# Attention scores in four row groups of the array, with the softmax's steps spread anew over the engines

## The edit

The key blocks now hold two heads per group of 32 rows, in a quarter of the columns, and the scores are made by eight matmuls of 32 rows and 154 columns each: four row groups, two halves of the heads, each group into a bank of its own. The value sums and the logits lie in the free ends of the same four banks. ScalarE copies all 1,232 scores to SBUF; VectorE takes the extremes there, for all 16 heads at once; GpSimd subtracts, and ScalarE exponentiates all heads in one instruction. GpSimd also normalises the tokens ahead of the queries. On TensorE the logits stand between the two halves of the value sums, and on ScalarE they are copied out ahead of the exponential. The loops of all four engines are written out.

```diff
-BANKS = ((0, 4), (4, 10), (10, 16))
+ROWS = 32
+RG = P // ROWS
+HR = ROWS // DK
+WIDE = KC * HR * NK
+PV_AT, LG_AT = WIDE, 512 - P
...
-        kblk = sb("kblk", [P, B * KC, FLAT])
+        keyroom = sb("keyroom", [P, 4928])
+        kblk = keyroom[:, 0:B * KC * HR * NK].rearrange("p (a f) -> p a f", a=B * KC)
...
-        pv_psum, lg_psum = score_ps[:, 3, 0:H * DV], score_ps[:, 0, 512 - P:]
+        pv_psum, lg_psum = score_ps[:, 0:KC, PV_AT:PV_AT + HH * DV], score_ps[:, KC, LG_AT:]
+        score_out = score_ps[:, :, 0:WIDE].rearrange("p g (c x) -> p g c x", c=KC)
...
+            def normalise(t, u, ln, i, to, done):
+
+                pool.tensor_scalar(to[:, u, :], xall[:, t, :], ln[1][:, i, 0:1], ln[3][:, i, 0:1], ALU.subtract,
+                                   ALU.mult).then_inc(s[done], 1)
...
+            def subtract_top(t):
+
+                v = t % 2
+                pool.wait_ge(s["top_done"], t + 1)
+                p = prob[:, v, :].rearrange("p (h k) -> p h k", h=H)
+                pool.tensor_tensor(p, top[:, v, :].rearrange("p (h a) -> p h a", a=1).broadcast_to([P, H, NK]), p,
+                                   ALU.subtract).then_inc(s["p_sub"], 1)
+
+            def step(k):
+                if k < 8:
+                    rstd(2 * k, k, 1, ln1, "aggr1", SETS * k + 1, "var1", "rstd1")
+                if there(k, GLAG):
+                    t = k - GLAG
+                    rstd(2 * t, t % 2, 1, ln2, "aggr2", t + 1, "var2", "var2")
+                    pool.wait_ge(s["var2"], 2 * t + 2)
+                    pool.tensor_scalar(ln2[3][:, t % 2, 1:2], ln2[1][:, t % 2, 0:1], ln2[3][:, t % 2, 0:1], -1.0, ALU.mult,
+                                       ALU.mult).then_inc(s["rstd2"], 1)
+                if there(k, SLAG):
+                    subtract_top(k - SLAG)
+                if there(k, 0):
+                    if k >= 2:
+                        pool.wait_ge(s["xT_ps"], k - 1)
+                    pool.wait_ge(s["rstd1"], 2 * k + 1 if k < 8 else 16)
+                    normalise(k, k % 2, ln1, k, xn, "xn_ready")
+                if k < 8:
+                    rstd(2 * k + 1, 8 + (SETS - 1) * k, SETS - 1, ln1, "aggr1", SETS * k + SETS, "var1", "rstd1")
                 if past(k, PICK + 1):
...
-            keys = kblk[:].rearrange("p (b c) (h k) -> p b c h k", c=KC, h=HH)
-            for h in range(HH):
+            keys = kblk.rearrange("p (b c) (h k) -> p b c h k", c=KC, h=HR)
+            link(dve.tensor_reduce(odd_even[:], head_of[:].rearrange("p (g h) -> p h g", h=HR), AX.X, ALU.add))
+            for h in range(HR):
                 link(dve.tensor_scalar(keys[:, :, 0, h, :], score_ps[:, 2, 0:B * NK].rearrange("p (b k) -> p b k", b=B),
-                                       head_of[:, h:h + 1], None, ALU.mult), True)
+                                       odd_even[:, h:h + 1], None, ALU.mult), True)
...
-                    many = score_ps[:, 1:3, 0:MANY * NK].rearrange("p q (h k) -> p q h k", h=MANY)
-                    few = score_ps[:, 0, 0:FEW * NK].rearrange("p (h k) -> p h k", h=FEW)
-                    p = prob[:, v, FEW * NK:].rearrange("p (q h k) -> p q h k", q=2, h=MANY)
-                    dve.wait_ge(s["s_ps"], t + 1)
-                    dve.tensor_reduce(top[:, v, 0:FEW], few, AX.X, ALU.min).then_inc(s["top_done"], 1)
+                    dve.wait_ge(s["s_out"], t + 1)
+                    if t >= 2:
+                        dve.wait_ge(s["p_sub"], t - 1)
+                    dve.tensor_reduce(top[:, v, :], prob[:, v, :].rearrange("p (h k) -> p h k", h=H), AX.X, ALU.min
+                                      ).then_inc(s["top_done"], 1)
                 if picking:
                     if at == 0:
                         load_logits(q // LT)
                     most_of(q, at, 0)
-                if there(k, SLAG):
-                    dve.tensor_reduce(top[:, v, FEW:].rearrange("p (q h) -> p q h", q=2), many, AX.X, ALU.min
-                                      ).then_inc(s["top_done"], 1)
                 if draining:
                     order_some()
                 if picking:
                     take_out(q, at, 0)
-                if there(k, SLAG):
-                    dve.wait_ge(s["top_done"], 2 * t + 2)
-                    if past(t, 2):
-                        dve.wait_ge(s["pt_ps"], 3 * (t - 1))
-                    dve.tensor_tensor(p, top[:, v, FEW:].rearrange("p (q h a) -> p q h a", q=2, a=1)
-                                      .broadcast_to([P, 2, MANY, NK]), many, ALU.subtract).then_inc(s["s_sub"], 1)
...
-                    pv = pv_psum.rearrange("p (h d) -> p h d", d=DV)
-                    inverse = den[:, v, :].rearrange("p (h a) -> p h a", a=1)
-                    dve.wait_ge(s["pv_ps"], t + 1)
-                    dve.reciprocal(inverse, pv[:, :, DK:DV]).then_inc(s["den_done"], 1)
+                    pv = pv_psum.rearrange("p c (h d) -> p c h d", d=DV)
+                    inverse = den[:, v, :].rearrange("p (c h a) -> p c h a", c=KC, a=1)
+                    dve.wait_ge(s["pv_ps"], KC * t + KC)
+                    dve.reciprocal(inverse, pv[:, :, :, DK:DV]).then_inc(s["den_done"], 1)
...
+                if there(k, SLAG):
+                    t, v = k - SLAG, (u + SLAG) % 2
+                    act.wait_ge(s["s_ps"], t + 1)
+                    if t >= 2:
+                        act.wait_ge(s["pt_ps"], 3 * (t - 1))
+                    act.activation(prob[:, v, :].rearrange("p (c g x) -> p g c x", c=KC, g=RG), score_out, ACT.Copy
+                                   ).then_inc(s["s_out"], 1)
                 if there(k, TLAG):
                     turn_out(k - TLAG, (u + TLAG) % 2, "xT_ps", xt_ps, xT, "xT_sb")
                 if there(k, DLAG):
                     probs_out(0)
+                if there(k, GLAG):
+                    t, v = k - GLAG, (u + GLAG) % 2
+                    if t >= 2:
+                        act.wait_ge(s["x2T_ps"], t - 1)
+                        act.wait_ge(x2_stored[v], 8 * (t - v))
+                    act.wait_ge(s["rstd2"], t + 1)
+                    act.activation(x2[:, v, :], xall[:, t, :], ACT.Identity, bias=ln2[3][:, v, 1:2],
+                                   scale=ln2[3][:, v, 0:1]).then_inc(s["x2_ready"], 1)
+                if there(k, DLAG):
                     probs_out(1)
-                if there(k, TLAG):
-
-                    turn_out(k - TLAG, (u + TLAG) % 2, "q_ps", q_psum, qT, "q_sb", -DK ** -0.5)
+                if there(k, GLAG):
+                    turn_out(k - GLAG, (u + GLAG) % 2, "x2T_ps", xt_ps, x2T, "x2T_sb")
                 if there(k, DLAG):
                     probs_out(2)
                 if there(k, OLAG):
                     turn_out(k - OLAG, (u + OLAG) % 2, "oT_ps", ot_ps, oT, "oT_sb")
-                if there(k, SLAG):
-                    t, v = k - SLAG, (u + SLAG) % 2
-                    act.wait_ge(s["top_done"], 2 * t + 1)
-                    if past(t, 2):
-                        act.wait_ge(s["pt_ps"], 3 * (t - 1))
-                    for h in range(FEW):
-                        act.activation(prob[:, v, h * NK:(h + 1) * NK], score_ps[:, 0, h * NK:(h + 1) * NK], ACT.Exp,
-                                       bias=top[:, v, h:h + 1], scale=-1.0).then_inc(s["p_exp"], 1)
-                if there(k, GLAG):
-                    t, v = k - GLAG, (u + GLAG) % 2
-                    if past(t, 2):
-                        act.wait_ge(s["x2T_ps"], t - 1)
-                        act.wait_ge(x2_stored[v], 8 * (t - v))
-                    act.wait_ge(s["rstd2"], t + 1)
-                    normalise(t, v, ln2, v, x2, "x2_ready")
-                if there(k, GLAG):
-                    turn_out(k - GLAG, (u + GLAG) % 2, "x2T_ps", xt_ps, x2T, "x2T_sb")
-                if there(k, SLAG):
-                    t, v = k - SLAG, (u + SLAG) % 2
-                    act.wait_ge(s["s_sub"], t + 1)
-                    act.activation(prob[:, v, FEW * NK:], prob[:, v, FEW * NK:], ACT.Exp).then_inc(s["p_exp"], 1)
-                if there(k, 0):
-                    if past(k, 2):
-                        act.wait_ge(s["xT_ps"], k - 1)
-                    act.wait_ge(s["rstd1"], SETS * min(k, 8 - 1) + 1 if isinstance(k, int) and k < 8 else NT)
-                    normalise(k, u, ln1, one(k, 1), xn, "xn_ready")
+                if there(k, TLAG):
+
+                    turn_out(k - TLAG, (u + TLAG) % 2, "q_ps", q_psum, qT, "q_sb", -DK ** -0.5)
                 if there(k, GLAG):
                     t, v = k - GLAG, (u + GLAG) % 2
                     act.wait_ge(s["lg_ps"], t + 1)
                     if past(t, 8):
                         act.wait_ge(s["loaded"], t // LT + 1)
                     j = t // 2 % 4
-                    act.activation(logit[G2 * v:G2 * v + E, one(j * P, P)], lg_psum[G2 * v:G2 * v + E, :], ACT.Copy
+                    act.activation(logit[G2 * v:G2 * v + E, j * P:j * P + P], lg_psum[G2 * v:G2 * v + E, :], ACT.Copy
```

(172 more changed lines are left out.)

33 lines of the change are left out of this document (15 added, 18 removed).

## The program it belongs to

```python
def _layernorm(x, axis=-1, eps=1e-05):
    m = jnp.mean(x, axis=axis, keepdims=True)
    v = jnp.var(x, axis=axis, keepdims=True)
    return (x - m) / jnp.sqrt(v + eps)
...
    def _L0_xattn_ref(query, key, value, mask, Wq, Wk, Wv, Wo):
        ...
        def proj(x, W, N):
            return (x @ W).reshape(B, N, NUM_HEADS, D_KEY).transpose(0, 2, 1, 3)
        Q = proj(query, Wq, Nq)
        K = proj(key, Wk, Nk)
        V = proj(value, Wv, Nk)
        scores = jnp.einsum('bhqd,bhkd->bhqk', Q, K) / np.sqrt(D_KEY).astype(np.float32)
        scores = jnp.where(mask[:, None, None, :] == 0, NEG_INF, scores)
        ...
            causal = jnp.triu(jnp.ones((Nq, Nk), dtype=jnp.bool_), k=1)
            scores = jnp.where(causal[None, None, :, :], NEG_INF, scores)
        attn = jax.nn.softmax(scores, axis=-1)
        out = jnp.einsum('bhqk,bhkd->bhqd', attn, V)
        out = out.transpose(0, 2, 1, 3).reshape(B, Nq, D_MODEL)
        return out @ Wo

    def _L0_ffn_ref(x, Wr, W1, b1, W2, b2):
        ...
        cap = int(CAP_FACTOR * T / E)
        logits = xf @ Wr.T
        vals, idx = jax.lax.top_k(logits.T, cap)
        w = jax.nn.softmax(vals, axis=-1)
        xg = xf[idx]
        h = jax.nn.gelu(jnp.einsum('ecd,esdm->ecsm', xg, W1) + b1[:, None], approximate=False)
        y = jnp.einsum('ecsm,esmk->ecsk', h, W2) + b2[:, None]
        y = y.reshape(E, cap, D) * w[..., None]
        out = jnp.zeros_like(xf).at[idx.reshape(-1)].add(y.reshape(-1, D))
        return out.reshape(orig_shape)
    x = x + jnp.tanh(g_xattn[0]) * _L0_xattn_ref(_layernorm(x, axis=-1), ctx_1024, ctx_1024, mask_BxS2_if1, ...)
    x = x + jnp.tanh(g_ffn[0]) * _L0_ffn_ref(_layernorm(x, axis=-1), ...)
```

## The kernel as it stood

| what | value |
|---|---|
| median of 3 runs | 678.16 us (677.76 to 683.89) |
| the profiled execution's own time | 684.21 us |
| its span in the profile | 682.4 us |
| TensorE (PE) busy | 577.8 us, 85% |
| VectorE (DVE) busy | 391.3 us, 57% |
| ScalarE (ACT) busy | 303.4 us, 44% |
| GpSimd (POOL) busy | 259.9 us, 38% |
| stretch 180 to 260 us of it: PE, DVE, ACT, POOL busy | 79.96, 77.16, 52.50, 12.61 of 80 us |
| stretch 430 to 680 us (experts): PE, DVE, ACT, POOL busy | 227.35, 55.71, 92.36, 137.30 of 250 us |

### One profiled run, no edit

The page is one execution under the profiler, slowest core; times in us unless marked ns, Lnnn a source line. Parts: engine busy times, 40 slices in busy tenths (PEclk is TensorE's granted clock), DMA queues, the critical chain, the costliest instruction groups (busy, mean ns, idle before and its releaser), DMA issues. The chain is left out here.

```text
span 682.4 us, 14911 instructions
## 1 busy us (share of the span) xinstructions
PE 577.8 (85%) x4510; PEld 503.4 (74%) x4510; DVE 391.3 (57%) x1284; ACT 303.4 (44%) x879; POOL 259.9 (38%) x440
## 2 busy tenths in 40 slices
PE   5789999999999999996100499999999898899992
PEld 3568888888888888884000499998888787799991
DVE  2747679999999999999999022222212212222221
ACT  0246666666666666662002044443333333334440
POOL 3255631111111111111210665565555556467531
PEclk9779999999999999996555599999999999999996
DMA  8990000200020002000741199999999899873322
GB/s 237 359 358 21 17 17 16 78 17 15 15 77 15 16 11 77 15 22 16 241 137 38 46 270 295 273 290 253 256 258 270 215 280 249 232 186 57 57 28 23
DMA packets 79704, 91.35 MB, mean 134 GB/s; under 512 B 8453, under 2 KB 53158, under 8 KB 79654
## 3 DMA queue, kind: packets, MB, share of 16 engines
q1 hardware_dynamic: 67455, 76.88, 34.2%
q0 software_dynamic: 10752, 12.64, 11.9%
q10 hardware_dynamic: 1447, 1.18, 0.8%
HBM read 75.21 MB, written 15.47 MB: 133 GB/s over the span
## 5 line engine op out<-in xcount | busy, mean ns | idle before, releaser
L966 ACT ACTIVATE probT<-score_ps,b1T 128x128 f32<-128x128 f32 x384 | 109.5, 368 | 186.0 <-PE score_ps L1172 186.0
L1172 PE MATMUL score_ps<-xT,w 128*128 128x128 f32 x1024 | 134.5, 286 | 0.5 <-DVE xT L824 0.5
L1172 PEld LDWEIGHTS score_ps<-xT,w 128*128 128x128 f32 x1024 | 128.1, 200 | 2.6 <-DVE xT L824 0.9
L841 DVE TENSOR_SCALAR x<-bank,meta 128x256 f32<-128x256 f32 x48 | 23.2, 483 | 169.9 <-DMA out_dram<-x,meta 147.0
L460 POOL DMA_INDIRECT out_dram<-x,meta x48 | 77.5, 1616 | 97.7 <-DVE x L841 73.4
L1061 PE MATMUL score_ps<-kblk,qT 128*128 (+3 forms) x256 | 80.0, 452 | 2.6 <-DVE prob L631 1.3
L387 POOL TENSOR_SCALAR ln_var<-ln_mv 128x1 f32<-128x1 f32 x64 | 14.1, 220 | 176.0 <-DVE ln_mv L682 146.7
L1107 PE MATMUL score_ps<-proj,probT 124*128 (+4 forms) x640 | 74.3, 273 | 0.0
L1107 PEld LDWEIGHTS score_ps<-proj,probT 124*128 124x128 f32 (+1 forms) x640 | 74.0, 192 | 0.1
L1061 PEld LDWEIGHTS score_ps<-kblk,qT 128*128 128x128 f32 x256 | 44.7, 197 | 26.6 <-issue 18.9
L442 POOL DMA_INDIRECT meta<-table,slot_of x48 | 47.3, 986 | 32.5 <-DMA table<-prob 18.1
(11 more groups left out here) (180 smaller groups left out, 981.9 us busy)
## 6 DMA issues: line engine op xcount, KB each, us to landing
w<-in_L_ffn_W_dram SPq DMA_DIRECT2D x160, 256.0 KB, 4.2
xall<-in_L_ffn_W_dram SPq DMA_DIRECT2D x60, 256.0 KB, 4.2
proj<-in_L_ffn_W_dram SPq DMA_DIRECT2D x20, 256.0 KB, 4.0
xall<-in_x_dram SPq DMA_DIRECT2D x8, 512.0 KB, 10.3
normed<-x SPq DMA_DIRECT2D x32, 128.0 KB, 1.7
out_dram<-xall SPq DMA_DIRECT2D x8, 512.0 KB, 3.4
table<-prob ACTq DMA_DIRECT2D x2, 384.0 KB, 4.9
meta<-table,slot_of POOLq DMA_INDIRECT x48, 3.9
```

Source lines behind the costliest of these rows:

```text
L966: act.activation(hT[:, e % 2, m, :], h_psum[e % 2][:, m, :], ACT.Gelu, bias=b1T[:].rearrange("p n c -> p (n c)")[:, NM * e + m:NM * e + m + 1]
L1172: mm = pe.matmul(h_psum[e % 2][:, m, :], w1[e % W][:, sl, k, c::2], xgT[:, e % 2, k, :], start=(k == 0), stop=(k == KC - 1))
```

## A guess before measuring

It took a circle of waits through VectorE, TensorE and ScalarE to bound picking steps at 9.1 us: +15 us over 25 steps, less about 1 us in each of five earlier steps and 2 in preparation, +8: 686 us, range 667 to 705.

## On the chip

The edit cost 2.9% of the run time.

The changed kernel took 700.79 us (median of 4 runs, 696.85 to 702.79), the kernel before beside it 680.45 us (4 runs). The ratio is 1.029, with a 95% interval of 1.022 to 1.036: slower by about 20 us. The profiled execution of the changed kernel took 696.85 us and has a span of 694.3 us.

The account below looks back on a forecast made before the run.

Parts of the forecast that it names:

- the stretch that was to bring the loss: The 25 attention-loop steps that also pick experts: each 0.6 us above the earlier 8.53 us, +15 us in all.
- a step that was to bring a gain: The five full attention-loop steps before picking: TensorE limits them and gives back about 1 us each.
- In the five full steps before, which have no picking, TensorE is the limit and gives back about 1 us each: Attention-loop steps ahead of picking: less TensorE work was to shorten each of the five by about 1 us.
- The ring: Picking steps: waits from VectorE's reduction through division, next scores and ScalarE's copy back to reduction, 9.1 us per step.
- The stretch on VectorE: VectorE from reduction to the end of the division: 7.06 us before, about 6.3 after losing the subtraction.
- the copy: ScalarE's copy of 1,232 scores before VectorE's next reduction: 1.2 us, from 0.97 for 924.
- The scores: TensorE's score matmuls between the division and ScalarE's copy: 1.1 us in the sum for a picking step.
- the handing over: Semaphores and pipeline fill between the engines in a picking step: about 0.5 us.
- the base: Length of one attention-loop step before the change, 8.53 us, with TensorE and VectorE both full.
- The row groups: TensorE's score matmuls in four row groups side by side: 2.34 us become perhaps 0.8 to 1.5.
- GpSimd's subtraction: Subtraction moved from VectorE to GpSimd in each attention step: about 2.5 us, beside VectorE's sorting and off the path.
- The preparation: Work ahead of the attention loop: it makes a quarter of the key blocks, an estimated gain of 2 us.

## Looking back

### Why the prediction was right or wrong

The prediction said 686 us with a range of 667 to 705 and slower as the likeliest case. The time was 700.8 us against 680.5, slower by 2.9%: the direction and the range held, the reason given for them did not. The forecast difference was +8 us, the measured one +20. That the direction held is luck: the stretch that was to bring the loss cost 1 us, and a step that was to bring a gain made the loss.

A step of the attention loop works on one tile of each stage; steps 5 to 8 are full but pick no tokens yet, and from step 9 on VectorE also picks the experts' tokens. The end of the loop is the moment at which the lists of picked tokens are ready.

**Main cause.** GpSimd makes the reciprocal deviation for the router norm. The change put that work a step later in GpSimd's order, behind the deviations of three more tiles, which it makes in the first eight steps. And it put the norm and its transposes in front of the value sums, on ScalarE and TensorE. So in steps 5 to 8 TensorE stood still for 2.87, 2.30, 2.42 and 0.54 us, waiting for ScalarE, which waited for GpSimd, and behind the first three gaps it ran stretches of nine to ten microseconds at a granted clock of 0.56 to 0.62, mostly at 1.2 GHz, where the kernel before held 1.00. These four steps took 52.7 us and not 33.2, which is 19.5 of the 20.8 us by which the loop ended later. With the norm put back in front on GpSimd alone, they took 31.8 us and the kernel 682.2 us, 1.0037 times the one before. With GpSimd left as changed and the norm put back behind the value sums, they took 32.2 us and the kernel 680.0 us, a ratio of 1.000. Either half undone takes the loss of these steps away: it needs both. With unused matmuls in the gaps the clock stayed at 1.00, the four steps took 44.0 us and the kernel 693.1: of the 20.9 us between 52.7 and 31.8, 8.7 are the clock and 12.2 the waiting, as it is at the full clock (up to 0.5 of it are the unused matmuls themselves). In the changed kernel itself the visible waits add up to 8.1 us, since the slower TensorE comes to them later.

**"In the five full steps before, which have no picking, TensorE is the limit and gives back about 1 us each": the step that failed.** TensorE does less there, 8.5 us a step before, but its order was taken as free of new waits. The norm's way (statistics on VectorE, deviation on GpSimd, scaling on ScalarE, transposes on TensorE) was not followed through the reordered programs at all, though both moves could be read from the code. Forecast -5 us, measured +19.5 in steps 5 to 8. Even with the late wait gone the gain was not there in this size: with the norm in front on GpSimd steps 6 to 8 took 7.97 us each, about 0.6 less than before, steps 5 to 8 together 1.4 less, and step 4 took 1.2 us more, for a reason that was not looked into.

**The ring was right as a mechanism and mis-sized as a term.** It is the circle of waits from VectorE's reduction through its sorting and its division of the value sums to the next scores on TensorE, their copy on ScalarE and the next reduction. It was put at 9.1 us, 0.6 above the step of before in 25 steps, +15 us. It closed in 8.61 us. The stretch on VectorE was right (6.3 forecast, 6.26 measured) and so was the copy (1.20 us forecast and measured). The scores took 0.81 us and not 1.1, and the handing over about 0.3 us and not 0.5. And the base was too low: 8.53 us was a single step, while steps 10 to 32 of the kernel before took 198.95 / 23 = 8.65 us on average. So ring and old limit came out level, 1.0 us over 23 steps. That the ring is the limit now is shown by two runs: with the scores over all 128 rows, 1.53 us longer, the step grew by 1.51 us, to 10.12; with one MAX8 of VectorE moved out of the ring it fell from 8.61 to 8.38 us. It is also why the shorter work of TensorE and VectorE brought nothing there: both wait in it, 0.71 and 0.76 us a step.

**The row groups.** One tile's scores in four row groups were put at 0.8 to 1.5 us; the groups run side by side: sixteen instructions of 154 columns took 0.81 us on 32 rows each and 2.34 us on 128 rows. That is 2.9 times. The Trainium skill, "TensorE: Matmul & The Clock Gate", section "Measured speedup vs the span model", gives 3.07 times for four row groups at 512 columns; this case comes near it, with 2.9 at 154 columns.

**GpSimd's subtraction** was put at 2.5 us and took 2.25; it lay off the path, as forecast. VectorE's own took 1.11 us for 924 values, 1.48 us scaled to 1,232 by estimate, so GpSimd took 1.5 times as long; the two are not quite the same work, since VectorE read the scores from PSUM and GpSimd reads them from SBUF. The Trainium skill, "GPSIMD Engine Reference", section "Engine selection", says about 2 times for two inputs; the measured ratio is smaller. What was missed is that GpSimd's order for the router norm, and not its load, was on the path.

**The preparation** was put at 2 us. The first division came 6.1 us sooner, of which step 4 gave back 1.3. The first scores started at 29.72 us and not at 34.01, and those of the first tiles, at the lower clock there, gained too (16 instructions in 1.41 us, where the kernel before took 4.00 us for 8). With full key blocks and the scores over all 128 rows again the first division came only 1.1 us sooner than in the kernel before.

**Not in the sum at all: the end of the loop.** From the division of step 32 to the finished lists the changed kernel takes 7.1 us more. It is the second half of the same change: in the last steps, where no scores are left, the value sums and the output projection wait behind the norm. In step 34 TensorE waits 1.94 us for it ahead of the sums, and that step takes 11.16 us and not 7.08. With the norm back behind the value sums this stretch took 76.6 us (82.5 with the change, 75.4 before); with the norm early on GpSimd but still in front of the sums it stayed at 82.5 us, and also putting GpSimd's filing of the picked values in front took only 1.2 us off.

**What stays open.** Four variants without the late wait (the norm early; the same with a MAX8 out of the ring; the same with the filing early; the norm behind the value sums) have their lists ready, in their profiles, between 4.8 us before and 0.2 us after the kernel before, but their times lie 0 to 0.4% above it. From the lists to the end the profiled executions took between 297 us (the changed kernel) and 306 us (the kernel before) for the same work, much of it a chain of scatters to HBM of 4 to 7 us each. These are single executions: that of the kernel before took 684.2 us, 3.8 above its median, that of the changed kernel 696.9, 3.9 below its own, which is most of the difference of 9 us. The clock does not make it, with 0.96 behind the lists in both, nor do the engines' busy times (TensorE 272.0 and 268.9 us); the scatters carry 57% of the last chain there in the kernel before and 41% in the changed one. The 20.8 us between their lists and the 20.3 between the medians agree. Whether what is left is chance or a gain in the loop that does not arrive in full at the end was not tried.

### What to carry to other kernels

When work moves between engines, follow each result that another engine waits for through every reordered program, in the first and last iterations too, where an engine has extra duties or nothing hides a wait: a chain of tiny instructions of little over 1 us in the wrong place cost more here than all the large terms of the sum. Here an early, tiny result had to stand ahead of bulk work on the engine that makes it, or behind independent work on the engine that uses it: for steps 5 to 8 either was enough, for the last steps only the second helped. And price a gap on TensorE at more than its length when, as here, the matmuls after it run at the lower clock: 12.2 us of waiting cost 8.7 us more.

### What was not expected of the hardware

- Weight loads of 32 rows went side by side as well: the sixteen of one set of scores took 0.61 us together, one per 38 ns, though each lasted 184 ns on average. Loads of 124 or 128 rows came one per 0.11 to 0.12 us, in step with their matmuls (8 in 0.90 to 0.97 us).
- Gaps of 2.3 to 2.9 us on TensorE were followed by nine to ten microseconds at a granted clock of 0.56 to 0.62 (windows from 61, 75 and 89 us), while a wait of 0.7 us in the picking steps left the clock at 1.00 from 100 to 260 us of the changed kernel.
- A normalisation of 128x256 that took ScalarE 0.59 us took GpSimd 1.24 us, as a tensor_scalar with two column operands.
